# Pooling matmuls of the second and third stage: picks widened by ScalarE, rows in two float32r parts

### What does this kernel compute?

```python
def _pool_max(h, edge_src, edge_dst):
    pooled = jax.ops.segment_max(h[edge_src], edge_dst, num_segments=N)
    cnt = jax.ops.segment_sum(jnp.ones((edge_dst.shape[0],), h.dtype), edge_dst, num_segments=N)
    return jnp.where((cnt > 0)[:, None], pooled, jnp.zeros((), h.dtype))
...
h1 = jax.nn.relu(embeddings @ Wp1.T + bp1)
p1 = _pool_max(h1, edge_src, edge_dst)
x = jax.nn.relu(jnp.concatenate([embeddings, p1], axis=1) @ Wm1.T + bm1)
p2 = _pool_max(x, edge_src, edge_dst)
y2 = jax.nn.relu(jnp.concatenate([x, p2], axis=1) @ Wm2.T + bm2)
x = _layernorm(y2 + x, ln2_g, ln2_b)
p3 = _pool_max(x, edge_src, edge_dst)
...
```

### Which lines change?

In the second and third stage (`l` is 1 or 2) the rows are split into two float32r parts, of which ScalarE makes the first and VectorE the second by a subtraction, and the picks are widened from bf16 to float32r by ScalarE, chunk by chunk, into four slots. The picks are loaded by chunks into eight slots. In all three stages the two feature halves of a column chunk now come one after the other. TensorE no longer waits at a group's end for its own last product. The first stage keeps three bf16 parts.

```diff
@@ -163,6 +165,12 @@
         h_rest = sb("h_rest", [P, 2, D])
+
+        h_two = nc.alloc_sbuf_tensor_at("h_two", [P, H_SLOTS, 2, D], F32R, offset=place["h_parts"])
+        assert place["h_rest"] == place["h_parts"] + 6 * H_SLOTS * D
+        o_stored = nc.alloc_sbuf_tensor_at("o_stored", [P, N_SLOTS, CHUNK], BF16, offset=place["o_ring"])
+        o_wide = nc.alloc_sbuf_tensor_at("o_wide", [P, W_SLOTS, CHUNK], F32R, offset=place["o_ring"] + 2 * N_SLOTS * CHUNK)
+        assert 2 * N_SLOTS + 4 * W_SLOTS <= 2 * O_SLOTS * CHUNKS
         listing = [place["h_parts"]]
...
@@ -430,7 +438,24 @@
-            return NPOOL * (n // NT) + POOL_OF[n % NT] + 1
+            return NCHUNK * (n // NT) + FH * CHUNKS * (POOL_OF[n % NT] + 1)
+
+        def pool_at(i):
+
+            g, at = divmod(i, FH * CHUNKS)
+            return g, at, at // FH, at % FH
+
+
+        PICKS = [(g, ch, s) for g in range(NPOOL) for ch in range(CHUNKS) for s in POOLS[g]]
+        WIDENED = [0]
+        for ts in POOLS:
+            WIDENED += [WIDENED[-1] + len(ts) * (ch + 1) for ch in range(CHUNKS)]
+
+        def wide_at(l, q):
+            return (l - 1) * len(PICKS) + q
+
+
+        LOADED = [len(range(u, NT, O_SLOTS)) if u < O_SLOTS else 0 for u in range(N_SLOTS)]
...
@@ -528,18 +553,21 @@
-            def load_picks(n):
-                l, s = divmod(n, NT)
-                if n >= O_SLOTS:
-                    sp.wait_ge(picks_used, used_by(n - O_SLOTS))
-                    if n - O_SLOTS < NT:
-                        sp.wait_ge(picks_out[n % O_SLOTS], 16 * ((n - O_SLOTS) // O_SLOTS + 1))
-                if l:
+            def load_picks(s):
+                if s >= O_SLOTS:
+                    sp.wait_ge(chunk_ready, used_by(s - O_SLOTS))
+                    sp.wait_ge(picks_out[s % O_SLOTS], 16 * ((s - O_SLOTS) // O_SLOTS + 1))
+                sp.dma_start(o_ring[:, s % O_SLOTS, :], IDX[POOL_OF[s]:POOL_OF[s] + 1, 0:CHUNKS * CHUNK].to_broadcast([P, CHUNKS * CHUNK])
+                             ).then_inc(picks_in[s % O_SLOTS], 16)
+
+            def load_chunk(l, q):
+                u = wide_at(l, q)
+                _, ch, s = PICKS[q]
+                if u >= N_SLOTS:
+                    sp.wait_ge(picks_moved, NT + u - N_SLOTS + 1)
+                if l == 1:
                     sp.wait_ge(picks_out[s % O_SLOTS], 16 * (s // O_SLOTS + 1))
-                    picks = O[s * P:(s + 1) * P, :]
-                else:
-                    picks = IDX[POOL_OF[s]:POOL_OF[s] + 1, 0:CHUNKS * CHUNK].to_broadcast([P, CHUNKS * CHUNK])
-                sp.dma_start(o_ring[:, n % O_SLOTS, :], picks).then_inc(picks_in[n % O_SLOTS], 16)
+                sp.dma_start(o_stored[:, u % N_SLOTS, :], O[s * P:(s + 1) * P, ch * CHUNK:(ch + 1) * CHUNK]).then_inc(picks_in[u % N_SLOTS], 16)
...
@@ -561,18 +589,24 @@
                             store_picks(s)
-                    if at == 0 and g:
+                    if l == 0 and at == 0 and g:
                         for s in POOLS[g - 1]:
-                            if l * NT + s + O_SLOTS < LAYERS3 * NT:
-                                load_picks(l * NT + s + O_SLOTS)
+                            if s + O_SLOTS < NT:
+                                load_picks(s + O_SLOTS)
+                    if l and i % FH == 0:
+                        k = i // FH
+                        for q in range(WIDENED[max(0, k - 1)] + N_SLOTS, min(WIDENED[k] + N_SLOTS, len(PICKS))):
+                            load_chunk(l, q)
                     for k in range(steps_by(l, i - 1) // HALF, steps_by(l, i) // HALF):
                                      s_ring[:, HALF * (k % 2):HALF * (k % 2 + 1), :].rearrange("p t d -> p (t d)")).then_inc(max_stored[k % 2], 16)
-                for s in POOLS[NPOOL - 1]:
-                    if l * NT + s + O_SLOTS < LAYERS3 * NT:
-                        load_picks(l * NT + s + O_SLOTS)
+                if l + 1 < LAYERS3:
+                    if l == 0:
+                        sp.wait_ge(chunk_ready, NCHUNK)
+                    for q in range(N_SLOTS):
+                        load_chunk(l + 1, q)
             for c in range(NG):
...
@@ -1258,16 +1291,19 @@
                 v.wait_ge(high_done, n + 1)
+                if l:
+                    v.tensor_tensor(halves(h_two[:, n % H_SLOTS, 1, :]), rows_of(l, s), halves(h_two[:, n % H_SLOTS, 0, :].bitcast(F32)),
+                                    ALU.subtract).then_inc(low_done, 1)
+                    return
                 if n >= 2:
-            def less_mid(l, s):
-                n = l * NT + s
-                v.wait_ge(rest_done, n + 1)
-                v.wait_ge(mid_done, n + 1)
-                v.tensor_tensor(h_parts[:, n % H_SLOTS, 2, :], h_rest[:, n % 2, :], h_parts[:, n % H_SLOTS, 1, :], ALU.subtract
+            def less_mid(s):
+                v.wait_ge(rest_done, s + 1)
+                v.wait_ge(mid_done, s + 1)
+                v.tensor_tensor(h_parts[:, s % H_SLOTS, 2, :], h_rest[:, s % 2, :], h_parts[:, s % H_SLOTS, 1, :], ALU.subtract
                                 ).then_inc(low_done, 1)
...
@@ -1292,8 +1328,8 @@
                                 less_high(l, s)
-                            if at == (1 if first else 5):
-                                less_mid(l, s)
+                            if l == 0 and at == 5:
+                                less_mid(s)
                     if i - 3 in TURNED:
...
@@ -1558,21 +1592,35 @@
                 if n >= H_SLOTS:
-                    act.wait_ge(picks_used, used_by(n - H_SLOTS))
+                    act.wait_ge(chunk_ready, NCHUNK if l == 1 and s < H_SLOTS else used_by(n - H_SLOTS))
+                if l:
+                    act.activation(h_two[:, n % H_SLOTS, 0, :].rearrange("p (h n) -> p h n", h=FH), rows_s, ACT.Copy).then_inc(high_done, 1)
+                    return
                 act.activation(h_parts[:, n % H_SLOTS, 0, :].rearrange("p (h n) -> p h n", h=FH), rows_s, ACT.Copy).then_inc(high_done, 1)
-            def mid(l, s):
-                n = l * NT + s
-                act.wait_ge(rest_done, n + 1)
-                act.activation(h_parts[:, n % H_SLOTS, 1, :], h_rest[:, n % 2, :], ACT.Copy).then_inc(mid_done, 1)
-
-            def parts(l, s):
-                high(l, s)
-                mid(l, s)
+            def mid(s):
+                act.wait_ge(rest_done, s + 1)
+                act.activation(h_parts[:, s % H_SLOTS, 1, :], h_rest[:, s % 2, :], ACT.Copy).then_inc(mid_done, 1)
+
+            def parts(s):
+                high(0, s)
+                mid(s)
+
+            def widen(l, k):
+
+                for q in range(WIDENED[k], WIDENED[k + 1]):
+                    u = wide_at(l, q)
+                    act.wait_ge(picks_in[u % N_SLOTS], 16 * (LOADED[u % N_SLOTS] + u // N_SLOTS + 1))
+                    if u >= W_SLOTS:
+
+                        before_l, before_q = divmod(u - W_SLOTS, len(PICKS))
+                        g, ch, _ = PICKS[before_q]
+                        act.wait_ge(chunk_ready, (before_l + 1) * NCHUNK + FH * (CHUNKS * g + ch + 1))
+                    act.activation(o_wide[:, u % W_SLOTS, :], o_stored[:, u % N_SLOTS, :], ACT.Copy).then_inc(picks_moved, 1)
-                f, ch = divmod(i, CHUNKS)
+                _, _, ch, f = pool_at(i)
                 n = l * NCHUNK + i
...
@@ -1604,25 +1652,26 @@
             for s in POOLS[0]:
-                parts(0, s)
+                parts(s)
             for l in range(LAYERS3):
-                if l:
-                    for i in range(FH * CHUNKS):
-                        first_chunk(l, i)
-                        if i in TURNED:
-                            turned_tile(l, TURNED[i])
-                        for s in POOLS[1]:
-                            if i == 1:
+                for g in range(NPOOL):
+                    if l == 0:
+                        if g + 1 < NPOOL:
+                            for s in POOLS[g + 1]:
+                                parts(s)
+                        continue
+                    for ch in range(CHUNKS):
+                        k = CHUNKS * g + ch
+                        if k + 1 < CHUNKS * NPOOL:
+                            widen(l, k + 1)
+                        if ch < 3 and 3 * g + ch < NT:
+                            turned_tile(l, 3 * g + ch)
+                        if ch == 1 and g + 1 < NPOOL:
+                            for s in POOLS[g + 1]:
                                 high(l, s)
-                            if i == 4:
-                                mid(l, s)
-                for g in range(1 if l else 0, NPOOL):
-                    if g + 1 < NPOOL:
-                        for s in POOLS[g + 1]:
-                            parts(l, s)
-                    if l:
-                        for t in range(3 * g, min(3 * g + 3, NT)):
-                            turned_tile(l, t)
+                        if g == 0:
+                            for f in range(FH):
```

(43 more changed lines are left out.)

### Where does the old version spend its time?

The page is one execution under the profiler, slowest core; times in us unless marked ns, Lnnn a source line. Parts: engine busy times, 40 slices in busy tenths (PEclk is TensorE's granted clock), DMA queues, the critical chain, the costliest instruction groups (busy, mean ns, idle before and its releaser), DMA issues. The chain is left out here.

```text
span 2420.7 us, 35018 instructions
## 1 busy us (share of the span) xinstructions
PE 2080.6 (86%) x12071; PEld 1551.1 (64%) x12071; DVE 1509.3 (62%) x2844; ACT 579.2 (24%) x1195; POOL 1460.1 (60%) x1439
## 2 busy tenths in 40 slices
PE   1988899899799998989967997778987989999994
PEld 1877688788789997888845553337653565543343
DVE  8998811114644547433353579992699975689775
ACT  0001100000454434555444322212110022010015
POOL 1777777776777777777077727755567134467121
PEclk9968999999899998999978999999999999999997
DMA  8771034425455554555412448984677424567302
GB/s 332 279 246 37 2 127 146 136 84 156 125 155 137 137 136 116 154 140 137 118 53 75 144 183 296 328 279 140 224 251 268 154 92 149 200 212 256 103 29 69
DMA packets 168074, 387.53 MB, mean 160 GB/s; under 512 B 50269, under 2 KB 74951, under 8 KB 164716
## 3 DMA queue, kind: packets, MB, share of 16 engines
q1 hardware_dynamic: 114764, 320.30, 39.8%
q0 software_dynamic: 53152, 65.14, 9.9%
HBM read 256.02 MB, written 129.29 MB: 159 GB/s over the span
## 5 line engine op out<-in xcount | busy, mean ns | idle before, releaser
L1897 PE MATMUL bank<-o_ring,h_parts 128*128 128x392 bf16 x3600 | 668.6, 333 | 73.6 <-DVE XA L1231 44.0
L1897 PEld LDWEIGHTS bank<-o_ring,h_parts 128*128 128x128 bf16 x3600 | 330.2, 98 | 387.7 <-issue 97.3
L710 POOL DMA_INDIRECT rings<-pool_in,list_src x408 | 404.6, 992 | 281.1 <-DVE rings L1243 164.3
L1231 DVE TENSOR_TENSOR XA<-bank,XA 128x784 f32<-128x784 f32 x480 | 462.2, 970 | 118.7 <-PE bank L1897 118.1
L685 POOL DMA_INDIRECT places_and_list<-il_val,il_idx x392 | 453.8, 1158 | 134.9 <-issue 128.6
L626 POOL DMA_INDIRECT adjacency<-total,place_i x392 | 375.7, 958 | 147.2 <-issue 117.4
L1021 DVE TENSOR_TENSOR lo_ring<-a_ring,hi_ring 128x640 fp32r<-128x640 f32 x250 | 204.1, 825 | 268.7 <-ACT x_hi_ring L1445 264.5
L1756 PE MATMUL bank<-hi_ring,x_hi_ring 128*128 128x320 f32 x1000 | 236.2, 318 | 20.6 <-DVE lo_ring L1021 14.2
L1439 ACT ACTIVATE hi_ring<-a_ring 128x640 fp32r<-128x640 f32 x250 | 184.4, 737 | 226.8 <-DMA a_ring<-adjacency 199.9
L1758 PE MATMUL bank<-lo_ring,x_hi_ring 128*128 128x320 f32 x1000 | 233.4, 316 | 0.0
L1760 PE MATMUL bank<-hi_ring,x_lo 128*128 128x320 f32 x1000 | 232.9, 315 | 0.0
(11 more groups left out here) (276 smaller groups left out, 2634.2 us busy)
## 6 DMA issues: line engine op xcount, KB each, us to landing
a_ring<-adjacency SPq DMA_DIRECT2D x315, 320.0 KB
running_max<-rings SPq DMA_DIRECT2D x102, 512.0 KB, 3.5
adjacency<-AT SPq DMA_DIRECT2D x25, 1600.0 KB, 13.6
o_ring<-picks SPq DMA_DIRECT2D x50, 784.0 KB, 6.0
o_ring<-places SPq DMA_DIRECT2D x25, 784.0 KB, 6.4
picks<-o_ring SPq DMA_DIRECT2D x25, 784.0 KB, 5.2
a_ring_b<-adjacency SPq DMA_DIRECT2D x60, 320.0 KB, 4.5
rings<-pool_in,list_src POOLq DMA_INDIRECT x408, 4.2
```

The costliest lines, as they stand in the source:

```text
L710: pool.indirect_dma_start(out=g_ring[:, u, :], out_offset=None, in_=H[l], in_offset=bass.IndirectOffsetOnAxis(ap=list_src[:, t:t + 1], axis=0)
L1231: v.tensor_tensor(run, got, run, ALU.max).then_inc(chunk_free, 1)
L1897: last = pe.matmul(out[o], h_parts[:, m % H_SLOTS, part, f * P:(f + 1) * P], o_ring[:, m % O_SLOTS, cols[o]], start=l < 2 and part == 0 an ...
```

### How long did it take before?

| | before |
|---|---|
| median of 3 runs | 2421.47 us (2417.9 to 2423.25) |
| the profiled execution | 2422.2 us, span 2420.7 us |
| TensorE matmul busy | 2080.6 us (86%) |
| TensorE weight load busy | 1551.1 us (64%) |
| VectorE busy | 1509.3 us (62%) |
| ScalarE busy | 579.2 us (24%) |
| GpSimd busy | 1460.1 us (60%) |
| the picks' matmuls (line 1897), 3600 | 668.6 us busy |

### What happened to the run time?

Run time went up by 4.7%.

The changed kernel takes 2535.52 us (median of 4 runs, 2530.19 to 2538.22) against 2419.68 us before: ratio 1.0473, 95% interval 1.0447 to 1.0498. It is slower by 116 us, where 70 us less was forecast. The profiled execution took 2530.19 us, its span is 2528.7 us.

What follows compares the result with a forecast made beforehand. TensorE was taken to set the pace in the second stage's pairs and third stage's end, VectorE in the second stage's singles. Gains of 18, 49 and 3 us made 70, giving 2352 us, range 2315 to 2392.

Steps and rivals of the forecast that it cites:

- The sum: All three stages: gains of 18 us in the second, 49 in the third, 3 for first stage and group ends; together 70.
- the third stage's end: Last 60 chunks of the third stage: 1.45 us a chunk now, near 1.1 later, a gain of 21 us.
- the forecast gain of 49 us: Third stage: pairs 14 us, singles among the running-max steps 14, the last 60 chunks 21.
- The float32r step: Pick matmuls of second and third stage after the change: about 0.18 us each at 392 columns.
- The bf16 step: Matmuls of the kernel before: 17 took 2.98 us, 0.175 each.
- VectorE's waits for the first parts: Second stage: VectorE waits for ScalarE's first parts; pairs cut from 21 us to 11, singles' gain less 3.
- forecast to gain 18 us: Second stage: 11 us kept from 32 pairs, plus singles' dropped subtractions of 10 us, less 3 of waits.
- The strongest slower way: ScalarE's one order stalls VectorE some 4 us in each of 42 groups, 170 us, ending near 2500; slower given 0.05.

### Why was the prediction wrong?

**Main cause.** In the third pooling stage TensorE's clock fell to 0.50 behind short waits for VectorE, the first of 1.18 us, and with float32r picks and two mask matmuls of 21 rows in each chunk it came back only three times, for about a chunk each, and not at all in the last 260 us of the picks. The last chunks took 2.37 us each where they take 1.34 at full clock, and the stretch of the stage's pick matmuls grew from 332.5 to 453.8 us. With the mask matmuls at 128 rows, and nothing else different, the changed kernel took 2375.9 us instead of 2535.5. With bf16 operands in the same places it took 2405.5. With ScalarE making the first float32r part of the next tile's rows earlier, so that VectorE waited 7.4 us for these parts instead of 70.2, the clock fell 88 us later and the kernel took 2416.3 (these two are one run each). With that and the masks at 128 rows it took 2331.2. Not all of the 160 us of the 128 rows is the clock's: in the kernel before, at full clock, they saved 30.

**The sum counted fewer matmuls at an unchanged clock.** That is the step that failed. For the third stage's end it took 1.45 us a chunk in the kernel before and forecast near 1.1, which is four float32r steps of 0.18 us and two mask steps. The clock was carried over from the kernel before, whose rows showed 1.00. The chunk became 2.37 us, and the forecast gain of 49 us in this stage a loss of 121.

**Even at full clock the forecast gain was too large.** The float32r step was right: with full-row masks six matmuls took 1.06 us, 0.18 each. But the chunk before was 1.53 us, not 1.45, which had been worked out from VectorE's busy time, and the changed chunk with its 21-row masks took 1.34 at full clock, not 1.1: the sum put the two changes a chunk between matmuls of 21 and of 128 rows at nothing, and they cost 0.28 us. That leaves 0.19 us a chunk, an estimate of 11 us over the last 60 chunks where the sum had 21. The bf16 step was also taken too long, as 2.98 us over 17 matmuls, or 0.175: the 2.98 hold the whole record of the last one (0.33), and 16 steps in 2.65 us are 0.166 each.

**VectorE's waits for the first parts were seen, and priced too low.** The prediction took some 13 us off the second stage for them. They were 27.3 us there and 42.9 in the third stage. The second stage, forecast to gain 18 us, gained 2 (269.1 to 267.2). With ScalarE making the parts first it took 243.7 us: its pick matmuls save 25 us once those waits are nearly gone, where the forecast without its 13 us would be 31.

**The saving in matmuls is real, but in another kernel than the one forecast.** With 128-row masks on both sides and the waits for the parts nearly gone, the changed kernel took 2331.2 us and the kernel before 2390.5: 59 us less. The third stage's part of it is 308.1 - 267.0 = 41 us. That this is near the forecast 70 and 49 doesn't bear the forecast out: its sum was for 21-row masks and with the waits in place.

**The strongest slower way named the right chain, and came near the time by luck.** It saw VectorE stalled by ScalarE's order, 170 us in 42 groups, and ended near 2500 us. The stalls were 70.2 us, in 17 waits; what it left out is TensorE's clock.

**What stays open.** Why float32r picks and a 21-row mask together keep the clock down is not shown; no run shows what the clock follows. Two things were not parted: padding the masks fills rows and also takes away the changes of height, and bf16 operands have shorter weight loads too (records of 97 ns against 188). At half clock a single tile's chunk took 2.37 us with float32r picks and 2.18 with bf16, where twice the 1.06 us of the chunk with full-row masks would be 2.12. The records touch in all of these, so touching records seem to hide idle time of the array; that is inferred and was not measured apart. The Trainium skill, "TensorE: Matmul & The Clock Gate", Part 1, says of the clock that "the default state is throttled, and activity releases the throttle". This trace shows 240 us of touching matmul records at 0.50 without a release.

### What carries over to other kernels?

When a change takes work from an engine that had a backlog and ran at full clock, the sum must ask whether its new waits put the clock down and whether the stream behind them brings it back; read the granted clock of each stretch beside the busy share. Matmuls of few rows between full-row ones cost time on their own: padding a 21-row mask to 128 rows with zero weights saved 30 us in the kernel before and 160 in the changed one. Where an engine works in program order, make first what another engine waits for.

### What did the runs show of the hardware?

- Waits of about the same length were followed by the half clock in one stream and not in another. Among chunks of four float32r matmuls and two of 21 rows, waits of 1.18 and 1.02 us were followed by it at once or within two chunks. With the masks at 128 rows a wait of 1.02 us was not, and in bf16 chunks without masks one of 1.71 us was not; TensorE was busy 16.90 and 15.06 of 20 us there, at clock 1.00.
- With a gapless row of matmul records (20.00 of 20 us busy) the granted clock stayed at 0.50 for 240 us; among bf16 picks with the same 21-row masks it read 0.50 in the window from 2112 us and 1.00 in the one from 2120.
- Two switches a chunk between 21-row and 128-row matmuls cost 0.20 us in the bf16 kernel (1.53 against 1.33 us) and 0.28 with float32r picks (1.34 against 1.06). The Trainium skill, "TensorEngine Tiling (Array Packing)", Key Properties, says that changing the tiling mode drains the engine; the traces agree in so far as the time is lost at those switches, 0.10 us at each in the bf16 kernel. That a matmul of 21 rows runs in another tiling mode is not shown here.
